# Cross-attention and a routed feed-forward on one core: the last two tiles normalised on another engine, and the first weight cuts and low parts moved

**Profile.** One profiled execution on the slowest core, in us unless ns is written; L12 is line 12 of the kernel. 1 busy time (PEld: TensorE's weight loads), 2 busy tenths in 40 slices (PEclk: granted clock), 3 DMA queues, 4 the chain that ended last, 5 costly groups with the idle time before them and its releaser, 6 DMA issues.

```text
span 730.7 us, 15785 instructions
## 1 busy us (share of the span) xinstructions
PE 624.0 (85%) x5302; PEld 326.3 (45%) x5302; DVE 568.9 (78%) x926; ACT 461.5 (63%) x557; POOL 404.9 (55%) x456
## 2 busy tenths in 40 slices
PE   6999999766767777687777778689999999999995
PEld 3444444233434434343434346355555555555543
DVE  4997778999999999999999999874736447374430
ACT  6344359689878989898989897333444334353421
POOL 5254456545677878787877875415433454334503
PEclk9999999899999999999999998999999999999999
DMA  7777766999989999999999999258696977978624
GB/s 251 197 149 169 173 144 123 166 181 191 184 162 190 192 186 195 190 185 193 185 199 186 198 176 181 74 187 216 173 252 142 245 191 206 251 134 240 135 35 58
DMA packets 318516, 129.42 MB, mean 177 GB/s; under 512 B 293508, under 2 KB 293508, under 8 KB 318472
## 3 DMA queue, kind: packets, MB, share of 16 engines
q1 hardware_dynamic: 311296, 112.64, 72.1%
q0 software_dynamic: 7168, 16.26, 11.0%
q10 hardware_dynamic: 8, 0.01, 0.0%
HBM read 44.33 MB, written 12.06 MB: 77 GB/s over the span
## 4 chain that ended last, share of the span: by engine, by line
PE 51%; issue 13%; DVE 12%; DMA 8%; SPq 8%; ACT 3%; POOL 2%; ACTq 0%; DVEq 0%; POOLq 0%
PE psum L1655 46%; DMA work<-work 8%; DVE spare L1395 6%; DVE spare L1386 3%; SPq L483 3%; SPq L481 3%; ACT work L1062 3%; PE psum L1826 2%; SPq L450 1%; PE psum L1660 1%; PE psum L1975 1%; POOL work L672 1%; POOL out_dram L847 1%; PE psum L1785 1%; DMA work<-x_rows,slot_tok 1%
## 5 line engine op out<-in xcount | busy, mean ns | idle before, releaser
L1062 ACT ACTIVATE work<-spare,exp_bias 128x2048 uint8<-128x2048 f32 (+1 forms) x127 | 253.1, 1994 | 33.2 <-POOL exp_bias L678 21.5
L1395 DVE TENSOR_SCALAR_CACHE_REDUCE spare<-psum,q_step_now 128x1024 f32<-128x1024 f32 x128 | 162.5, 1275 | 2.9 <-PE psum L1826 2.8
L672 POOL CAST work<-work 128x2048 int16<-128x2048 uint8 x70 | 132.4, 1892 | 41.0 <-DMA work<-work 38.5
L1386 DVE TENSOR_SCALAR_CACHE_REDUCE spare<-psum,q_step_now 128x2048 f32<-128x2048 f32 x64 | 150.3, 2349 | 1.0 <-PE psum L1826 0.9
L1826 PE MATMUL psum<-keys_region,work 128*128 128x512 f16 x256 | 75.3, 397 | 44.1 <-DVE spare L1395 25.9
L835 POOL DMA_INDIRECT work<-x_rows,slot_tok x32 | 50.8, 1587 | 86.0 <-DVE slot_w L1587 71.9
L1826 PE MATMUL psum<-keys_region,bias_hl 128*128 128x512 f16 x256 | 71.0, 383 | 29.7 <-DVE spare L1395 22.9
L847 POOL DMA_INDIRECT out_dram<-keys_region,slot_tok x32 | 51.7, 1616 | 76.0 <-ACT keys_region L1155 69.2
L1655 PE MATMUL psum<-work,spare 128*128 128x480 f16 (+1 forms) x396 | 79.2, 360 | 0.9 <-DVE work L1565 0.9
L1785 PEld LDWEIGHTS psum<-values_region,work 128*128 128x128 f16 x2016 | 65.7, 96 | 31.8 <-POOL work L672 18.0
L1655 PE MATMUL psum<-work,keys_region 128*128 128x480 f16 x384 | 78.9, 366 | 0.0
(11 more groups left out here) (250 smaller groups left out, 1026.8 us busy)
## 6 DMA issues: line engine op xcount, KB each, us to landing
spare<-in_L_ffn_Wd_dram SPq DMA_DIRECT2D x8, 1024.0 KB, 15.5
spare<-in_L_ffn_Wg_dram SPq DMA_DIRECT2D x7, 1024.0 KB
spare<-in_L_ffn_Wu_dram SPq DMA_DIRECT2D x7, 1024.0 KB, 11.6
work<-in_ctx_dram SPq DMA_DIRECT2D x3, 1024.0 KB, 5.8
work<-work SPq DMA_TRANSPOSE x174, 3.7
token_region<-in_L_xattn_Wkv_dram SPq DMA_DIRECT2D x2, 1024.0 KB, 6.3
resid<-in_x_dram SPq DMA_DIRECT2D x2, 1024.0 KB, 8.6
out_dram<-work SPq DMA_DIRECT2D x8, 256.0 KB, 2.6
```

Source lines behind the costliest of these rows:

```text
L672: nc.gpsimd.tensor_copy(p_T_int[h % 4], pair_bytes[h % 4]).then_inc(unpacked, 1)
L1062: nc.scalar.activation(p_out, scores, ACT.Exp, bias=exp_bias[:, h % 4:h % 4 + 1], scale=-1.0, accum_out=p_sum[:, h:h + 1]).then_inc(exp_do ...
L1386: nc.vector.tensor_scalar(staged[h % 4], psum[:, at:at + 4, :].rearrange("p b k -> p (b k)"), q_step_now[:, h:h + 1], None, ALU.mult, ALU.min,
L1395: nc.vector.tensor_scalar(staged[h % 4][:, 1024 * c:1024 * c + 1024], psum[:, at:at + 2, :].rearrange("p b k -> p (b k)"), q_step_now[:, h ...
```

**Timings so far.**

| what | before |
|---|---|
| median of 3 runs (lowest to highest) | 734.25 us (729.81 to 736.99) |
| profiled execution, its own time / span | 732.51 us / 730.7 us |
| TensorE matmul / VectorE / ScalarE / GpSimd busy | 624.0 / 568.9 / 461.5 / 404.9 us |
| 0 to 441 us: TensorE / VectorE busy | 353.43 / 409.19 us |
| 441 to 457.4 us: TensorE / VectorE busy, granted clock | 13.36 / 14.72 us, 0.81 |
| 457.4 to 479 us: TensorE / VectorE busy, granted clock | 14.39 / 16.43 us, 0.92 |
| 479 to 730.7 us: TensorE / VectorE busy | 242.79 / 128.52 us |
| index cast of the first list (line 1544) | 0.17 us |
| store of the last tile's rows (line 455), issued | 461.2 us |

**Reference program.**

```python
def reference(x, ctx, Wq, bq, Wkv, bkv, Wp, bp, Wg, Wu, Wd, Wr, temperature):   # x: (2, 512, 512), ctx: (2, 1024, 512)
    x = x + cross_attention(_layernorm(x), ctx, Wq, bq, Wkv, bkv, Wp, bp)       # 16 heads, 8-bit rounding of q, k, v, probabilities
    x = x + ffn(_layernorm(x), Wg, Wu, Wd, Wr, temperature)
    return x

def _layernorm(x, axis=-1, eps=1e-05):
    m = jnp.mean(x, axis=axis, keepdims=True)
    v = jnp.var(x, axis=axis, keepdims=True)
    return (x - m) / jnp.sqrt(v + eps)

def ffn(x, Wg, Wu, Wd, Wr, temperature):                                        # 8 experts, 512 x 512 each
    weights = _golden_weights(x, Wr, temperature)    # sigmoid(x @ Wr / temperature), kept within a zone, else the two nearest
    gate = jnp.einsum('btd,edf->betf', x, Wg)
    up = jnp.einsum('btd,edf->betf', x, Wu)
    h = jax.nn.silu(gate) * up
    e_out = jnp.einsum('betf,efd->betd', h, Wd)
    return jnp.einsum('bte,betd->btd', weights, e_out)
```

**Modification.** For tiles 6 and 7 VectorE now computes only a factor and a shift for each row; ScalarE applies them to the rows. The low parts of tile 7's rows are computed on VectorE after its last choice of experts, no more on GpSimd. Two casts and a memset stand at the start of VectorE's part of the hand-over, and their tile has another home. Of four cuts of the first weights, one stands directly behind the list of indices, three stand between the copies of gathered rows. The indices are summed and cast in one step. On TensorE one small group of products and some unread products are placed or sized otherwise.

```diff
--- before.py
+++ after.py
@@ -194,7 +194,6 @@
         last_raw = view(keys_region, 6144, 512, F16, "p (l d) -> p l d", l=2)
 
         g_diff, g_ahead = (view(query_region, 512 * n, 512, F32, "p (t a b) -> p t a b", t=QT, a=E) for n in range(2))
-        tok_w = view(work, 11264, QT * E * 5 // 2, BF16, "p (t e c) -> p t e c", t=QT, e=E)
         slot = view(work, 11424, QT * E, F32, "p (t e) -> p t e", t=QT)
         masks = view(query_region, 1024, (QT + 1) * E // 2, F16)
         mask = masks[:, 0:QT * E].rearrange("p (t e) -> p t e", t=QT)
@@ -215,13 +214,14 @@
 
         scratch = sb("scratch", [P, P])
         bias_hl = sb("bias_hl", [P, 2, D], F16)
+        tok_w = bias_hl[:, :, :].rearrange("p n d -> p (n d)")[:, 0:QT * E * 5].bitcast(BF16).rearrange("p (t e c) -> p t e c", t=QT, e=E)
         bias_one = sb("bias_one", [P, P], F16)
         q_now = [view(work, 9728, 512, F16, "p (h q) -> p h q", h=HQ), bias_hl[:, :, :].rearrange("p n (h q) -> p (n h) q", h=HQ // 2)]
         bv_col = sb("bv_col", [P, DK])
         wr_raw = sb("wr_raw", [P, DK, E])
         wr_hl = sb("wr_hl", [P, 2, DK, E], F16)
         wr_centred = sb("wr_centred", [P, 2, DK, E], F16)
-        logit_scale = sb("logit_scale", [P, 1])
+        logit_scale, row_shift = (sb(n, [P, 1]) for n in ("logit_scale", "row_shift"))
         temp = sb("temp", [P, 1])
         r_temp = sb("r_temp", [P, 1])
         row_scales = sb("row_scales", [P, 5 * H])
@@ -305,7 +305,7 @@
         q_cleared = sem("q_cleared")
         q_now_ready, pool_passed = (sem(n) for n in ("q_now_ready", "pool_passed"))
         logits_full = sem("logits_full")
-        wr_centring, raw_hi, raw_cut, ranked = (sem(n) for n in ("wr_centring", "raw_hi", "raw_cut", "ranked"))
+        wr_centring, raw_hi, raw_cut, ranked, row_scaled = (sem(n) for n in ("wr_centring", "raw_hi", "raw_cut", "ranked", "row_scaled"))
 
         gate_exp, dist_ready = sem("gate_exp"), sem("dist_ready")
         mask_ready, count_full, n_ready = sem("mask_ready"), sem("count_full"), sem("n_ready")
@@ -823,7 +823,6 @@
             raw_low(0)
             raw_low(1)
             early_members(own)
-            rows_low(QT - 1)
 
 
             def gather(i, par):
@@ -1022,6 +1021,10 @@
             def normalise_rows(j):
                 act.wait_ge(norm_ready, 2 * j + 2)
                 nc.scalar.activation(x1_norm, x1, ACT.Identity, bias=x1_mean[:, 0:1], scale=x1_scale[:, 0:1]).then_inc(x1_normed, 1)
+
+            def normalise_last(j):
+                act.wait_ge(row_scaled, j - QT + 3)
+                nc.scalar.activation(x1_norm, x1, ACT.Identity, bias=row_shift[:, 0:1], scale=ln_rstd[:, 0:1]).then_inc(x1_normed, 1)
 
             def cut_rows(j):
                 act.wait_ge(x1_normed, j + 1)
@@ -1097,6 +1100,7 @@
                 if half:
                     ins.then_inc(w_hi[0], 1)
 
+            normalise_last(QT - 2)
             cut_rows(QT - 2)
             exp_logits(0, GATED[0], bank(LOGIT_BANKS[0]), r_temp[:, 0:1])
             for g in range(DK):
@@ -1120,8 +1124,9 @@
                 nc.scalar.activation(tok_T[:, DK * l:DK * l + DK, (QT - 1) * P:QT * P], bank(X1_BANKS[l]).rearrange("p (k t) -> p k t", k=DK),
                                      ACT.Copy).then_inc(x1T_out, 1)
             exp_logits(1, slice(QT - 2, QT - 1), bank(LOGIT_BANKS[1]), r_temp[:, 0:1])
-            act.wait_ge(norm_ready, 2 * (QT - 2) + 1)
+            act.wait_ge(row_scaled, 2)
             exp_logits(2, slice(QT - 1, QT), bank(LOGIT_BANKS[2]), logit_scale[:, 0:1])
+            normalise_last(QT - 1)
             cut_rows(QT - 1)
             cut_weights(0, 0, 1)
             act.wait_ge(dist_ready, 2)
@@ -1489,8 +1494,15 @@
                 nc.vector.tensor_tensor(mask[:, GATED[n], :], zone, best, ALU.add).then_inc(mask_ready, 1)
 
             var, y, t = ln_a[:, 0:1], ln_rstd[:, 0:1], ln_b[:, 0:1]
+
+            def row_scale_and_shift():
+                nc.vector.scalar_tensor_tensor(row_shift[:, :], ln1_mv[:, 0:1], -1.0, y, ALU.mult, ALU.mult).then_inc(row_scaled, 1)
+
             dve.wait_ge(const_ready, 9)
             dve.wait_ge(q_now_ready, 4 * QT)
+            nc.vector.memset(masks[:, QT * E:QT * E + E], 0.0)
+            own.mark(nc.vector.tensor_copy(tok_w[:, :, :, 0], tokens(token[:, 1, :])))
+            own.mark(nc.vector.tensor_copy(tok_w[:, :, :, 1], tokens(token[:, 2, :])))
             own.link(nc.vector.tensor_copy(slot_now[:, :], token[:, 2, :]))
             nc.vector.tensor_scalar(ident, column[:, :], slot_now[:, 0:1], None, ALU.is_equal).then_inc(ident_ready, 1)
             dve.wait_ge(x1_added, QT - 1)
@@ -1499,7 +1511,7 @@
             own.link(nc.vector.bn_aggr(ln1_mv[:, :], ln1_stats[:, 0, :]))
             own.link(nc.vector.tensor_scalar(var, ln1_mv[:, 1:2], LN_EPS, None, ALU.add))
             rsqrt(own, var, y, t)
-            nc.vector.tensor_scalar(x1_norm, x1, ln1_mv[:, 0:1], y, ALU.subtract, ALU.mult).then_inc(x1_normed, 1)
+            row_scale_and_shift()
             for g in range(DK):
                 dve.wait_ge(probs_turned[0], g + 1)
                 nc.vector.tensor_scalar(last_T[0][:, 512 * g:512 * g + 512], bank(PROB_BANKS[0][g]), SUBNORMAL, None, ALU.mult).then_inc(probsT_out[0], 1)
@@ -1519,18 +1531,16 @@
             own.link(nc.vector.bn_aggr(ln1_mv[:, :], ln1_stats[:, :, :].rearrange("p n s -> p (n s)")))
             own.link(nc.vector.tensor_scalar(var, ln1_mv[:, 1:2], LN_EPS, None, ALU.add))
             rsqrt(own, var, y, t)
-            nc.vector.tensor_tensor(logit_scale[:, :], y, r_temp[:, :], ALU.mult).then_inc(norm_ready, 1)
+            own.mark(nc.vector.tensor_tensor(logit_scale[:, :], y, r_temp[:, :], ALU.mult))
+            own.after(own.n)
+            row_scale_and_shift()
             nc.vector.tensor_reduce(g_rank[:, GATED[0], :], g_ahead[:, GATED[0]], AX.X, ALU.add).then_inc(ranked, 1)
-            dve.wait_ge(x1_cut, QT - 1)
-            nc.vector.tensor_scalar(x1_norm, x1, ln1_mv[:, 0:1], y, ALU.subtract, ALU.mult).then_inc(x1_normed, 1)
-            nc.vector.memset(masks[:, QT * E:QT * E + E], 0.0)
             closeness(1)
             compare(1)
             count_nearer(1)
             rank(1)
             members(1)
-            own.mark(nc.vector.tensor_copy(tok_w[:, :, :, 0], tokens(token[:, 1, :])))
-            own.mark(nc.vector.tensor_copy(tok_w[:, :, :, 1], tokens(token[:, 2, :])))
+            rows_low(QT - 1)
             dve.wait_ge(count_full, 1)
             place, count = bank(1)[:, 0:QT * E].rearrange("p (t e) -> p t e", t=QT), bank(1)[:, QT * E:QT * E + E]
             own.link(nc.vector.tensor_tensor(g_tmp[:, :, :], place, tokens(token[:, 0, :]), ALU.subtract))
@@ -1540,8 +1550,10 @@
                 nc.vector.tensor_scalar(select[:, t, :], slot_row[:, :], slot[:, t, 0:1], None, ALU.is_equal).then_inc(select_ready, 1)
             nc.vector.tensor_reduce(n_max[:, :], count, AX.X, ALU.max).then_inc(n_ready, 1)
             dve.wait_ge(list_full, 1)
-            own.link(nc.vector.tensor_reduce(slot_tok_f[:, :], psum[:, 4:4 + DK, 0:2], AX.X, ALU.add))
-            nc.vector.tensor_copy(slot_tok[0][:, :], slot_tok_f[:, :]).then_inc(slots_ready, 1)
+            with nc.allow_low_precision("whole numbers below 1024"):
+                nc.vector.tensor_reduce(slot_tok[0][:, :], psum[:, 4:4 + DK, 0:2], AX.X, ALU.add).then_inc(slots_ready, 1)
+            dve.wait_ge(w_hi[0], 1)
+            cut_columns(0, slice(0, P)).then_inc(first_cut, 1)
             dve.wait_ge(gate_exp, 5)
             own.mark(nc.vector.tensor_tensor(g_fb[:, :, :], g_fb[:, :, :], g_best[:, :, :], ALU.mult))
             own.link(nc.vector.tensor_tensor(g_w[:, :, :], g_w[:, :, :], g_zone[:, :, :], ALU.mult))
@@ -1554,16 +1566,17 @@
             own.link(nc.vector.tensor_tensor(g_tmp[:, :, :], g_w[:, :, :], tok_w[:, :, :, 2], ALU.subtract))
             own.link(nc.vector.tensor_copy(tok_w[:, :, :, 3], g_tmp[:, :, :]))
             nc.vector.tensor_tensor(tok_w[:, :, :, 4], g_tmp[:, :, :], tok_w[:, :, :, 3], ALU.subtract).then_inc(first_weights_listed, 1)
-            for m in range(2):
-                dve.wait_ge(w_hi[m], 1)
-                for n in range(2):
-                    cut_columns(m, slice(n * P, n * P + P)).then_inc(first_cut, 1)
             dve.wait_ge(first_weights_listed, 2)
             nc.vector.tensor_reduce(slot_w[0][:, :], bank(3)[:, 0:3 * DK].rearrange("p (s c) -> p s c", c=3), AX.X, ALU.add).then_inc(first_weights_listed, 1)
             for t in range(DK):
                 dve.wait_ge(rows_turned[1], t + 1)
                 nc.vector.tensor_copy(x_sel_T[0][:, t, DK:2 * DK, :].rearrange("p k t -> p (k t)"), bank(5 + 2 * (t % 2))
                                       ).then_inc(rows_out[1], 1)
+                if t == 0:
+                    dve.wait_ge(w_hi[1], 1)
+                if t < DK - 1:
+                    m, n = ((0, 1), (1, 0), (1, 1))[t]
```

(10 more changed lines are left out.)

**Effect.** Run time stayed within half a per cent, down by 0.28%.

| | before | changed |
|---|---|---|
| median (lowest to highest) of 22 runs each | 731.49 us (728.14 to 736.99) | 728.1 us (726.76 to 732.15) |
| ratio of the times, 95% interval | | 0.9972 (0.9959 to 0.9986) |
| profiled execution, its own time / span | 732.51 / 730.7 us | 731.05 / 729.3 us |
| TensorE matmul / VectorE / ScalarE / GpSimd busy | 624.0 / 568.9 / 461.5 / 404.9 us | 623.4 / 567.5 / 463.0 / 403.7 us |

The kernel became 0.28% faster, 2.0 us, with an interval from 1.0 to 3.0 us (0.0014 and 0.0041 of 731.49). The two profiled spans differ by 1.4 us.

A forecast was written before the change was run, and what follows sets the result against it. One chain bounds the 38 us between attention and experts: VectorE's last rows and expert choice, list, GpSimd's gathers, first products. 1.2 + 0.9 - 0.1 + 0.8 + 0.4 - 0.4 = 2.8 us gives 731.4 us, between 727.5 and 735.

The forecast's parts named there:

- The first term: Before the experts: tile 6's normalisation, 2.14 us on VectorE, takes about 0.63 on ScalarE; last probabilities copied 1.2 us earlier.
- The second term: Choice of experts: triangle comparison falls from 1.28 to about 0.35 us with GpSimd idle, gaining 0.9; low parts cost 0.1.
- The third term: Gathers of the first rows: 1.49 us each beside weight cuts, 0.94 without; spreading the cuts gives back 0.8 us.
- The small terms: Folded index step and shorter fillers gain 0.4 us; memset, casts at the start and added shift cost about 0.4.
- The way to the other side: Tile 7's store lands after the earlier list, cuts between row copies delay products, TensorE's clock falls further: 736 us.

**Why the prediction was right, and where it was not.**

The forecast was 731.4 us in a range of 727.5 to 735, 2.8 us or 0.4% faster, with 0.92 on a change within 1%. The kernel took 728.1 us, and the ratio of 0.9972 (0.9959 to 0.9986) is a gain of 2.0 us. The direction, the range and about the size were right. The absolute time lies only 0.6 us above the lower end of the range, mostly because the forecast started from 734.25 us, the median of three runs, and 22 runs gave 731.49. And the sum came out about right by luck: its largest term was wrong, and a gain for which it had no term made up for a part of that.

**The cause of the gain** is that VectorE's chain between the attention stage and the first gather is shorter, about half of it because GpSimd no longer computes the low parts of tile 7's rows beside the choice of experts. With those put back on GpSimd alone, the way from the factor of tile 7's logits to VectorE's last result of the choice took 4.33 us, with them on VectorE 3.32. The same way took 4.72 us before. The other 0.4 us go with tile 7's normalisation, 0.54 us, which VectorE no longer does; the prediction had no term for it, and no run takes it alone. From the first selection to the written indices 2.71 us passed where it had been 3.28. In two kernels with GpSimd's last cast held back behind VectorE's work on tile 6, before and changed, so that the collision told of below is in neither, the change saved 1.93 us up to the first gather (26.10 and 24.17). Their medians, 730.69 and 728.78 us, differ by as much, though each ratio is uncertain by 0.2 to 0.25%, 1.5 to 1.8 us. The times alone don't show the cause: with the low parts back on GpSimd the ratio to the kernel before was 0.9975, for 0.9972 with the whole change. The stretches of the trace show it, with one profiled execution of each kernel.

**The first term, 1.2 us for moving tile 6's normalisation to ScalarE, failed.** The prediction saw that this instruction, 2.14 us, ended about when GpSimd's cast beside it did, and still took its time for work that a move would remove. It takes 0.55 us when it begins ahead of the cast; the rest was a collision: begun just behind the cast of 1.89 us, it waited for it. The shift that replaced it, one element per partition, waited for the same cast and took 1.55 us, and ScalarE then had 0.81 us more to do, where 0.63 was expected. From there to the division, VectorE's first step on the output of the last heads, the two profiles show 5.80 us before and 5.96 after, a loss of 0.16. With the cast held back, the shift took 0.16 us and 4.53 us passed. With tile 6 back on VectorE, in an execution without the collision, 4.60 us passed, and 4.76 in the kernel before with the cast held. So the move itself is worth 0.07 to 0.23 us.

The Trainium skill, on its page "SBUF — State Buffer" under "Who interferes with whom", says that a VectorE instruction with two inputs in SBUF contends with a GpSimd instruction that reads SBUF. The trace agrees: the shift reads two tiles and took 1.55 us beside the cast and 0.16 without it, while the scale just ahead of it, with one input, took 0.15 us beside the same cast. The count of inputs alone does not decide, though: the normalisation of 2.14 us reads one tile of 512 columns, besides two values per row, and waited too.

**The second term, 0.9 us for the comparison beside the low parts, held**: the comparison went from 1.28 to 0.28 us, and 1.0 us is what the low parts cost when they are put back. Their place on VectorE cost 0.02 us on the chain, for 0.1 expected.

**The third term, 0.8 us for the gathers, is half shown.** From the start of the first gather to the end of the last GpSimd took 6.07 us before and 5.02 after, and with the cuts together again the gathers took 1.49 us again. To the first expert's products 0.62 us of that arrived in the two profiles (10.54 and 9.92). But with the same short gathers 10.26, 11.11 and 11.12 us passed in other kernels, where TensorE's clock had fallen ahead of them: the 12 products behind the list, which nobody reads and which only fill a wait, took 5.14 us in the last two of these and 2.75 in the changed kernel, and the gathered rows waited for them. With the cuts together 10.54 and 10.87 us passed at such a low clock (and 12.26 in an execution whose clock fell a second time). So among the profiles with a low clock the term does not show at all, and how much of it reaches the time on average is open.

**The small terms**: 0.57 us for the folded index step and the shorter unread products between the list's products together, for 0.4; 0.31 us lost at the start, where the memset and the casts stand, for 0.4.

**The way to the other side** was named with the right parts and the wrong size. The last tile's store does end last before the first gather in the changed kernel, by 0.13 us; before the change it had landed three us ahead of the indices. The room is used up: with the cast held and half of the 12 unread products taken out, the store held the first gather back by 0.30 us, and a still shorter list would gain little there. The clock did fall further around the last projection, 0.56 against 0.92, and the addition of the projection came 1.06 us later than before. But that belongs to the profiled execution: in the six profiled experiments, none of which has the collision, the clock was at 1.00 there, and that stretch took 3.34 or 3.35 us. In both profiles that have it, TensorE had waited for VectorE's copies just ahead, busy for 1.71 and 1.51 of 3 us. So the fall may be a further price of the collision; that is not shown.

One thing stays open. Taking the collision out of the kernel before, or out of the changed one, moved neither time by more than the intervals (ratios 1.0002 and 0.9979 to the kernel before, for 0.9972 with the change alone). In the two profiles that have it, it cost 1.04 us before (5.80 against 4.76) and 1.43 in the changed kernel (5.96 against 4.53). Intervals of 1.5 to 1.8 us either way cannot tell such a cost from none. In three profiles where nothing held the cast back, VectorE came first and did not wait, so it probably costs less on average than in those two; how often it happens wasn't counted.

**What to carry to other kernels.**

When an instruction takes far longer than others of its shape, look at what ran on the engine that shares its way to memory, before pricing a move: if it is waiting, a smaller instruction in the same place can wait for the same end. Move the neighbour away or hold it back, and take care that two engines' phases can shift from one execution to the next, so that one profile shows a collision and another none. When a list gets shorter, see what else its first user waits for, and how much room that has left. In a chain of 40 us made of small steps, read the gain from the distance between marks; whole times here scatter by more than the change is worth.

**What the runs showed of the hardware that was not expected.**

- A VectorE instruction on a single element per partition took 1.55 us beside a GpSimd cast of 1.91 us, and ended with it. In the profiles here it depends on which begins first: the normalisation of 0.55 us that began 0.22 us ahead of the cast was not slowed, and the cast took 2.07 us, not 1.89.
- VectorE cuts with two inputs in SBUF slowed GpSimd's gather instructions from 0.95 to 1.49 us, in three kernels: before, before with the cast held, and the changed one with the four cuts together.
- The same 12 products of 512 columns took 2.75 us with the clock at 1.00 and up to 5.14 with it at 0.50. The clock was low from 464 to 468 us in the kernel before (0.57) and high in the changed one (1.00), yet low again (0.50 to 0.62) in all six profiled experiments. The Trainium skill, on the page "TensorE: Matmul & The Clock Gate", Part 1, says that the number of products at the low clock differs between runs of one kernel. These profiles are of different kernels and single executions, so no run here shows it.
